# Folding the query and key weights of a second attention, and moving work between engines in a quantised feed-forward

**Profiler page.** The page is one execution under the profiler, slowest core; times in us unless marked ns, Lnnn a source line. Parts: engine busy times, 40 slices in busy tenths (PEclk is TensorE's granted clock), DMA queues, the critical chain, the costliest instruction groups (busy, mean ns, idle before and its releaser), DMA issues. The chain is left out here.

```text
span 981.0 us, 24067 instructions
## 1 busy us (share of the span) xinstructions
PE 878.5 (90%) x7058; PEld 726.3 (74%) x7074; DVE 626.2 (64%) x2222; ACT 683.5 (70%) x1880; POOL 525.1 (54%) x992
## 2 busy tenths in 40 slices
PE   4899999999999999999995999979999776777775
PEld 4798889999888999889984455559999763444443
DVE  2566566666666666666665455356666756898894
ACT  3787777877787777877775555545555325999996
POOL 2655535555455544555444222745444834888885
PEclk9999999999999999999998899989999887999998
DMA  8100000000000000400000000001101000000001
GB/s 218 46 23 23 0 21 21 21 12 9 21 21 21 0 21 21 136 14 0 1 2 22 1 1 0 1 22 34 32 32 32 1 1 1 23 22 32 30 23 44
DMA packets 26537, 24.76 MB, mean 25 GB/s; under 512 B 5248, under 2 KB 25856, under 8 KB 26496
## 3 DMA queue, kind: packets, MB, share of 16 engines
q1 hardware_dynamic: 26208, 24.26, 8.1%
q10 hardware_dynamic: 288, 0.00, 0.0%
HBM read 20.06 MB, written 4.19 MB: 25 GB/s over the span
## 5 line engine op out<-in xcount | busy, mean ns | idle before, releaser
L383 POOL TENSOR_SCALAR probs<-probs,rowinv 128x128 f32<-128x128 f32 x256 | 96.0, 375 | 162.5 <-DVE rowinv L553 161.1
L458 ACT ACTIVATE probs<-probs,negmax 128x256 f32<-128x256 f32 x256 | 127.6, 498 | 0.0
L384 POOL TENSOR_SCALAR probs<-probs,rowinv 128x256 f32<-128x256 f32 x256 | 123.4, 482 | 0.0
L699 PE MATMUL bank<-ident,probs 128*128 128x128 f32 x768 | 107.1, 275 | 0.8 <-POOL probs L384 0.8
L547 DVE CUSTOM_DVE_ANT_0 probs<-bank,mask 128x256 f32<-128x256 f32 x256 | 107.4, 420 | 0.0
L686 PE MATMUL bank<-k_sb,q_sb 64*128 64x256 f32 (+1 forms) x1024 | 103.7, 343 | 3.0 <-ACT q_sb L449 2.3
L553 DVE RECIPROCAL rowinv<-rowsum 128x4 f32<-128x4 f32 x128 | 22.5, 175 | 128.8 <-ACT probs L458 128.8
L456 ACT ACTIVATE probs<-probs,negmax 128x128 f32<-128x128 f32 x256 | 100.5, 392 | 2.1 <-DVE negmax L547 2.1
L686 PEld LDWEIGHTS bank<-k_sb,q_sb 64*128 64x128 f32 x1024 | 87.5, 191 | 18.0 <-issue 11.6
L713 PE MATMUL bank<-probsT,v_sb 128*64 128x256 f32 (+1 forms) x1024 | 97.3, 332 | 1.3 <-DVE probsT L557 1.3
L545 DVE CUSTOM_DVE_ANT_0 probs<-bank,mask 128x128 f32<-128x128 f32 x256 | 73.3, 286 | 27.8 <-PE bank L686 26.7
(11 more groups left out here) (230 smaller groups left out, 2578.0 us busy)
## 6 DMA issues: line engine op xcount, KB each, us to landing
x_all<-in_x_dram SPq DMA_DIRECT2D x16, 256.0 KB, 2.8
ctx_sb<-in_ctx_dram SPq DMA_DIRECT2D x16, 256.0 KB, 2.9
ctx<-in_ctx_dram SPq DMA_DIRECT2D x16, 256.0 KB, 2.6
out_dram<-x_all SPq DMA_DIRECT2D x16, 256.0 KB, 2.1
raw<-in_L_xattn_W_q_dram SPq DMA_DIRECT2D x1, 1024.0 KB, 7.4
raw<-in_L_xattn_W_o_dram SPq DMA_DIRECT2D x1, 1024.0 KB, 10.1
raw<-in_L_ffn_w_gate_dram SPq DMA_DIRECT2D x1, 1024.0 KB, 7.6
raw<-in_L_ffn_w_up_dram SPq DMA_DIRECT2D x1, 1024.0 KB, 10.4
```

What stands on the lines that cost most here:

```text
L383: pool.tensor_scalar(probs[:, r, 0:P], probs[:, r, 0:P], rowinv[:, r, 0:1], 1.0, ALU.mult, ALU.mult)
L384: pool.tensor_scalar(probs[:, r, P:BLK], probs[:, r, P:BLK], rowinv[:, r, 1:2], 1.0, ALU.mult, ALU.mult).then_inc(norm_done, 1)
L458: act.activation(probs[:, r, P:BLK], probs[:, r, P:BLK], ACT.Exp, bias=negmax[:, r, 1:2], scale=-1.0, accum_out=rowsum[:, r, 1:2]).then_in ...
L699: i = pe.transpose(pT_bank[h][:, n * P:(n + 1) * P], probs[:, r, c:c + P], ident[:, :])
```

**Timings so far.**

| | us |
|---|---|
| time of the kernel, median | 984.67 |
| the profiled execution, time / span | 982.83 / 981.0 |
| busy: PE / DVE / ACT / POOL | 878.5 / 626.2 / 683.5 / 525.1 |
| 12 us inside stage 3 (728 to 740): PE / DVE / ACT / POOL busy | 12.00 / 7.61 / 5.44 / 6.07 |
| 40 us at the end of stage 3 (760 to 800): the same | 30.13 / 29.49 / 14.18 / 29.61 |
| 40 us inside stage 4 (880 to 920): the same | 29.88 / 36.00 / 36.93 / 35.31 |
| granted TensorE clock, of full speed: 690 to 760 / 760 to 800 / 800 to 840 / 840 to 960 | 1.00 / 0.87 / 0.79 / 1.00 |

**Task.**

```python
# x, ctx: (16, 256, 256) f32. Four residual stages:
x = x + tanh(g_xattn[0]) * L0_xattn(layernorm(x), ctx)   # stage 1: 16 heads, causal
x = x + tanh(g_ffn[0])   * L0_ffn(layernorm(x))          # stage 2: low rank, gelu
x = x + tanh(g_xattn[1]) * L1_xattn(layernorm(x), ctx)   # stage 3
x = x + tanh(g_ffn[1])   * L1_ffn(layernorm(x))          # stage 4

def L1_xattn(q_in, k_v, Wq, bq, Wk, bk, Wv, bv):         # one head of width 256
    q = q_in @ Wq + bq; k = k_v @ Wk + bk; v = k_v @ Wv + bv
    attn = softmax(einsum('bid,bjd->bij', q, k) * 256 ** -0.5)
    return einsum('bij,bjd->bid', attn, v)

def L1_ffn(x, w_gate, w_up, w_down):                     # 256 -> 1024 -> 256
    # act_quant: each row rounded to 127 steps of its largest magnitude
    # weight_quant: each weight rounded to -1, 0 or 1 times the mean magnitude
    return bitlinear(silu(bitlinear(x, w_gate)) * bitlinear(x, w_up), w_down)
```

**Modification.** In stage 3, Wq and Wk are multiplied once, in the first step of stage 2, and the scores are then a product of (x times the folded weight) with the context itself; the bias terms are kept as a row dot product of the normalised x with a vector (`rowW`). k is no longer formed. VectorE takes q's low part ahead of x's and c's, adds the residual one step later, and does the limiting of the weights. The gate is put on v. In stage 4 the normalisation of x goes from ScalarE to GpSimd, the offset of rounding is taken off by ScalarE while it copies the transposes out, the transposes read f32, the operations on two halves become one on two banks, and the loop is written out.

```diff
 # weights: Wq and Wk are folded into one 256x256 product, inside stage 2
-        w3 = [tuple(sb(n + part, [P, KD, D], F32R) for part in "HL") for n in ("wq3", "wk3", "wv3")]
+        wqkH, wqkL = (sb(n, [P, KD, D], F32R) for n in ("wqkH", "wqkL"))
+        wv3H, wv3L = (sb(n, [P, KD, D], F32R) for n in ("wv3H", "wv3L"))
+                def turn_weights():
+                    for w, done in ((0, w3_in[0]), (1, w3_in[1])):
+                        pe.wait_ge(done, 16)
+                        for j in range(KD):
+                            for m in range(KD):
+                                i = pe.transpose(y_bank[w][:, j * D + m * P:j * D + (m + 1) * P],
+                                                 w3R[w][:, m, j * P:(j + 1) * P], ident[:, :])
+                        i.then_inc(u_T, 1)
+
+                def fold_weights():
+                    pe.wait_ge(u_qT, 1)
+                    pe.wait_ge(u_kT, 2)
+                    for m in range(KD):
+                        for j in range(KD):
+                            i = pe.matmul(qq_bank[:, m * D:(m + 1) * D], wqT[:, j, m * P:(m + 1) * P], wkT[:, j, :],
+                                          start=(j == 0), stop=(j == KD - 1))
+                    i.then_inc(u_mm, 1)
+                    for j in range(KD):
+                        pe.matmul(y_bank[0][:, 0:D], bkB[:, j, :], wqT[:, j, :], start=(j == 0), stop=(j == KD - 1))
...
                         if f == 2 and inside(c0, k + 1, NC):
                             turn(c0 + k + 1)
+                            if isinstance(c0, int) and c0 + k == -1:
+                                turn_weights()
                         if f == 7 and inside(c0, k + 1, NC):
                             down1(c0 + k + 1)
+                            if isinstance(c0, int) and c0 + k == -1:
+                                fold_weights()
 # ScalarE, stage 2, chunk -1
                     if isinstance(c0, int) and c0 + k == -1:
+                        act.wait_ge(u_mm, 1)
+                        act.activation(flat(wqkH), qq_bank[:, :], ACT.Copy).then_inc(u_high, 1)
+                        high_part(act, THIRD)
                         magnitudes(act, 2, ternary[2])
 # GpSimd, stage 3
-                    if isinstance(b0, int) and b0 > 0 and k >= 1:
-
-                        w = ternary[k - 1]
-                        pool.tensor_scalar(w[:, :], w[:, :], -1.0, 1.0, ALU.max, ALU.min).then_inc(t_clip, 1)
 # VectorE, stage 3, the new order of one step
+                    if inside(b0, k - 1, NB):
+                        dve.wait_ge(m_bias, nth(b))
+                        dve.wait_ge(a_o, nth(TB * b))
+                        dve.wait_ge(a_inv, nth(b))
...
+                    if inside(b0, k, NB):
+                        dve.wait_ge(a_exp, nth(TB * (b + 1)))
+                        dve.wait_ge(a_res, nth(TB * b))
+                        dve.reciprocal(ainv[:, :], asum[:, :]).then_inc(a_inv, 1)
+                    if inside(b0, k + 1, NB):
+                        low_biased(KD * (b + 1), a_qH, aqL, q_b, keyT, aqH, a_qL)
                     if inside(b0, k + 2, NB):
                         dve.wait_ge(a_xTH, nth(b + 3))
                         low(axL[:, par, :, :], halves(xT_b), axH[:, par, :, :], a_xTL)
                         dve.wait_ge(a_cTH, nth(b + 3))
                         low(acL[:, par, :, :], halves(cT_b), acH[:, par, :, :], a_cTL)
...
-                        low_biased(KD * (b + 1), a_kH, akL, k_b, bkT, akH, a_kL)
-                        low_biased(KD * (b + 1), a_qH, aqL, q_b, bqT, aqH, a_qL)
...
+                        dve.tensor_tensor(anm[:, :], aneg[:, :], au[:, 1 - par, :], ALU.subtract).then_inc(a_max, 1)
...
+                        dve.scalar_tensor_tensor(out=abias[:, :], in0=anm[:, :], scalar=SCALE, in1=ausc[:, 1 - par, :],
+                                                 op0=ALU.mult, op1=ALU.add).then_inc(a_bias, 1)
+                    if isinstance(b0, int) and b0 > 0 and k <= 3:
+                        w = ternary[k - 1]
+                        dve.tensor_scalar(w[:, :], w[:, :], -1.0, 1.0, ALU.max, ALU.min).then_inc(t_clip, 1)
+                    if inside(b0, k + 3, NB):
+                        dve.wait_ge(m_xn, nth(b + 4))
+                        dve.wait_ge(a_u, nth(TB * (b + 3)))
+                        for t in range(TB):
+                            dve.scalar_tensor_tensor(out=adot[:, t, :], in0=mxn[:, t, :], scalar=1.0, in1=rowW[:, :], op0=ALU.mult,
+                                                     op1=ALU.mult, accum_out=au[:, 1 - par, t:t + 1]).then_inc(a_u, 1)
...
+                        dve.tensor_scalar(au[:, 1 - par, :], au[:, 1 - par, :], rowC[:, 0:1], None, ALU.add).then_inc(a_row, 1)
...
+                        dve.tensor_scalar(ausc[:, 1 - par, :], au[:, 1 - par, :], SCALE, None, ALU.mult).then_inc(a_row, 1)
 # TensorE, stage 3
-                        rows(k_b, w3[1], acH[:, nxt, :, :], acL[:, nxt, :, :], a_k)
+                        rows(q_b, (wqkH, wqkL), axH[:, nxt, :, :], axL[:, nxt, :, :], a_q)
...
-                        rows(q_b, w3[0], axH[:, nxt, :, :], axL[:, nxt, :, :], a_q)
...
+                        by_token(s_bank3[nxt], aqH, aqL, acH[:, nxt, :, :], acL[:, nxt, :, :], a_s)
                     if inside(b0, k, NB):
                         pe.wait_ge(a_pTs, nth(b + 1))
...
-                        by_token(s_b, aqH, aqL, akH, akL, a_s)
 # stage 4: the loop
-        def loop4(eng, step):
-
-            for k in range(-4, 2):
-                step(0, k)
-            with eng.Fori(0, (NT - 8) // 4) as it:
-                for k in range(2, 6):
-                    step(it * 4, k)
-            for k in range(2, 10):
-                step(NT - 8, k)
+        def loop4(step):
+            for i in range(-5, NT + 3):
+                step(i)
 # GpSimd, stage 4: x's normalisation comes in, zhq and zxq go
+                        pool.tensor_scalar(zxn[:, n % 4, :], x_all[:, n, :], zrs[:, 0:1], 0.0, ALU.mult, ALU.add).then_inc(z_xm, 1)
...
+                        pool.tensor_scalar(zxn[:, n % 4, :], zxn[:, n % 4, :], znm[:, 0:1], 1.0, ALU.add, ALU.mult).then_inc(z_xn, 1)
...
-                        pool.tensor_scalar(zhq[:, k % 2, :], zh[:, k % 2, :], -ROUND, 1.0, ALU.add, ALU.mult).then_inc(z_hb, 1)
...
-                        pool.tensor_scalar(zxq[:, :], zxn[:, par, :], -ROUND, 1.0, ALU.add, ALU.mult).then_inc(z_qb, 1)
 # ScalarE, stage 4
+                        act.activation(zxT[:, n % 2, :, :], xq_bank[:, 0:D].rearrange("p (k n) -> p k n", k=KD), ACT.Copy,
+                                       bias=-ROUND).then_inc(z_xTs, 1)
...
+                        act.activation(zg[:, :, :], g_banks, ACT.Silu, scale=zdeq[:, n % 3, 0:1]).then_inc(z_silu, 1)
...
+                        act.activation(zhT[:, n % 2, :, :], chunks(hT_banks), ACT.Copy, bias=-ROUND).then_inc(z_hTs, 1)
...
-                        act.activation(zxn[:, par, :], x_all[:, i + 3, :], ACT.Identity, scale=zrs[:, par:par + 1],
-                                       bias=znm[:, par:par + 1]).then_inc(z_xn, 1)
 # VectorE, stage 4
-                        dve.tensor_copy(zxT[:, :, :], xq_bank[:, 0:P].bitcast(BF16).rearrange("p (k n) -> p k n", k=KD)).then_inc(z_xTs, 1)
...
+                        dve.scalar_tensor_tensor(out=zh[:, n % 2, :].rearrange("p (h m) -> p h m", h=2), in0=u_banks,
+                                                 scalar=zdeq[:, n % 3, 1:2], in1=zg[:, :, :], op0=ALU.mult, op1=ALU.mult).then_inc(z_h2, 1)
 # TensorE, stage 4: the transposes read f32, not bf16
+                            m = pe.transpose(xq_bank[:, j * P:(j + 1) * P], zxn[:, n % 4, j * P:(j + 1) * P], ident[:, :])
...
+                            m = pe.transpose(hT_banks[:, j // 4, (j % 4) * P:(j % 4 + 1) * P], zh[:, n % 2, j * P:(j + 1) * P], ident[:, :])
```

More of the change, by code:

```diff
@@ L60, in sem @@
             return whole.enter_context(nc.semaphore(name))
[L62 removed]
+        banks = whole.enter_context(nc.psum_tensor("banks", [P, 8, 512], F32))
+        bank = [banks[:, i, :] for i in range(8)]
         x_all = sb("x_all", [P, NT, D])
@@ L96, in flamingo @@
         biases_scaled = sem("biases_scaled")
+        u_T, u_qT, u_kT, u_mm, u_vec, u_high, u_low, u_vecs = (sem(n) for n in (
+            "u_T", "u_qT", "u_kT", "u_mm", "u_vec", "u_high", "u_low", "u_vecs"))
         const_done, const_bf16 = sem("const_done"), sem("const_bf16")
@@ L781, in flamingo @@
         fqH, fqL = (sb(n, [P, CH], F32R, p2) for n in ("fqH", "fqL"))
+        wqT, wkT = (sb(n, [P, KD, D], F32, p2) for n in ("wqT", "wkT"))
+        bkB = sb("bkB", [P, KD, P], F32, p2)
         x_bank, p_bank, h_bank, qq_bank, y_bank = bank[0:2], bank[2], bank[3:5], bank[5], bank[6:8]
@@ L925, in down2 @@
                         pe.wait_ge(f_qL, nth(c))
+                        if isinstance(c, int) and c == 0:
+                            pe.wait_ge(u_low, 1)
                     for g in (f, f + 1):
@@ L942, in up2 @@
```

(145 more changed lines are left out.)

267 lines of the change are left out of this document (113 added, 154 removed).

**After the run.** Faster: a run takes 4.6% less time than it did.

The kernel took 939.4 us after the change (median of four, 938.28 to 941.95), against 984.65 before: a ratio of 0.9543, with a 95% interval of 0.9521 to 0.9564, or 45 us less. The profiled execution took 941.95 us with a span of 940.1.

The account below looks back on a forecast made before the run. TensorE was taken to pace stage 3, GpSimd's limiting its end, three engines near 90% busy stage 4. Sum: 984.7 - 17 - 3 - 9 + 3 - 8 + 1 = 951.7 us; predicted 951.5, 8 in 10 between 938 and 966.

Parts of the forecast that it names:

- The end of stage 3: End of stage 3: limiting on VectorE frees its held 128x2 operation; 38 us to stage 4 becomes 29, 9 us less.
- Thirteen batches of stage 3: Stage 3 batches: without k's 12 matmuls TensorE loses 1.4 us; 1.3 us saved a batch, 17 us over 13.
- The start of stage 3: Start of stage 3: one k product at a low clock and two weight splits go, 3 us less.
- Folding in stage 2: First step of stage 2: products, copies and two more ScalarE copies ahead of the first gelu, 3 us more.
- Stage 4: Stage 4: a tile falls from 4.55 to 4.3 us, 8 us less over 32 tiles; filling a deeper pipeline, 1 us more.
- The way to the other side: Stage 3 batches stretch to 9.5 us, stage 4 tiles take 4.7 us; ends at 992 us; chance of slower 0.03.

**Why the prediction was right in direction, and where its sizes were off.**

The main cause of the 45 us is three separate gains. With the limiting of the weights alone moved from GpSimd to VectorE the kernel before fell by 14.0 us, because VectorE's small operations, and TensorE behind them, were no longer held for about 6 us at a time. With the old stage 4 put back into the kernel after, 13 us were lost. What lies between those two kernels, folding Wq and Wk with the new order in stage 3, took the time from 968.23 to 950.02 us, 18.2 us. The forecast was 951.5 us with a range of 938 to 966; 939.4 lies at its lower edge, because two terms were too small: the end of stage 3 by 9 us and stage 4 by 6. Misses the other way, in the batches and at the start of stage 3, took 4 to 5 us of that back, so the total is closer than its terms.

**The end of stage 3 (forecast 9 us less, measured 18).** This is the term that was furthest off. The mechanism was read rightly: GpSimd's 7.08 us limiting held VectorE's 128x2 bias for 6.14 us, until 780.51 us, where the limiting ended at 780.48. But the length without the hold was put at 29 us. With the limiting alone moved, the stretch took 22.8 us in place of 37.9, and with k's products gone too 20.0. So the hold, counted as 9, cost 15.1 us. The forecast named one held operation, and a second, the gate's 128x2 product, was held for 5.76 us behind the next limiting; and TensorE's clock fell to a mean of 0.79 in the stretch, where it stayed at 1.00 in both kernels without the hold, which made the same products 5.9 us longer (25.24 us busy against 19.33). The other 2.8 us are k's products in the last batches: the sum counted 13 batches and gave these none.

The Trainium skill (SBUF — State Buffer, Who interferes with whom) says that VectorE and GpSimd share one port pair under an exclusive lock: whoever issues first has it for the whole instruction, and the other is blocked fully, not slowed. By that rule, the trace agrees where the held operation takes one tensor and a scalar: the bias and the gate (6.14 and 5.76 us) each ended within 0.05 us of the end of a limiting. A two-tensor difference in the run with the limiting back on GpSimd was let go after 4.43 us, inside one, and the same difference a batch later ran at 0.16 us inside another, 5.0 us after its start. There the traces differ from a lock that is kept for the whole operation.

**Thirteen batches of stage 3 (forecast 17 us less, measured 14).** k's 12 matmuls are gone and the dot product stands on VectorE, as forecast, and a batch fell from 8.70 to 7.62 us. VectorE's load was no obstacle: the forecast wrote 6.5 us a batch (its own terms, 7.61 us in 12 less 0.87 plus 1.5, give 6.1), and 80.06 us in 99 are 6.2. The 8.70 less 1.41 that TensorE had to lose leave 7.29. Of the other 0.33 us, 0.30 are waits for q's low part: in these 13 batches the scores start 0.42 us on the mean behind v's last product, where products follow each other 0.12 us apart, and always just after q's low part ends. ScalarE's high part (0.84 us) and VectorE's low part (0.88 us) of q follow each other and end 2.1 us after q's last product starts, and the transposes and v's product fill 2.0 of it, in some batches less. In the kernel before the product with the values lay there as well; the change put the scores ahead of it. The forecast did not look at which of VectorE's operations TensorE would wait for. A run with the scores behind the product with the values again was not made. The order on VectorE keeps the wait small: with the low parts of x and the context put ahead of q's, the kernel took 951.01 us, 14 us more, and TensorE waited 12.6 us for q's low part in 13 batches where it had waited 1.8 by the same view. Most of what folding gives depends on that order.

**The start of stage 3 (forecast 3 us less, measured 1.4, and 1.6 to 1.8 in three other traces with the same code there).** The weight splits are gone there, but VectorE's first dot product stands ahead of the second batch's statistics, and TensorE waited 4.54 us for GpSimd's normalised x, where it had waited 3.63.

**Folding in stage 2 (forecast 3 us more, measured 2.5 in the profiled execution and 1.3 in the four other traces).** So the cost was put too high. The first gelu comes 1.8 us later, counted from the stage's first transposes, behind the folded product and the copies added on ScalarE; part of that is won back before the stage ends.

**Stage 4 (forecast 8 us less and 1 more for the fill, measured 14.6 less in the trace and 1.5 more; 13 by the run).** The forecast took 4.3 us a tile from a balance of three nearly full engines; it became 4.13, from one row maximum of h to the next. (The 0.46 us that it gave ScalarE's new copy is not in the rows that it names; the copy took 0.39.) What it missed is that the tile before was long by waits as much as by full engines. The largest on TensorE, 850 to 950 us in the kernel before (waiter, line, releaser: us in total, times, longest):

```profile
PE bank L1350 <- DVE zxT L1319: 19.3, 21, 1.3
```

These are the wide products waiting for VectorE's copy of the transposed x, which went to ScalarE; VectorE's wait for GpSimd's small product (5.5 us in 22 tiles before) went too. With a copy of x put back on VectorE the kernel took 947.65 us, 10 us more. That points to the copy's move as the largest part of the stage's gain, but does not measure it: the copy put back takes 0.43 us, and the old one took 0.28. The fill costs more than the 1.5 us between the two traces, for the old stage 4 starts sooner behind the new stage 3: from the last residual adds to the first silu it is 9.9 us with the old stage 4 there, and 13.0 with the new one, 3 us where 1 was forecast. Writing the loop out alone gave 2 us. How the rest divides between the single operations over two banks and the wait on GpSimd was not tried.

**The way to the other side** (a slow loop of VectorE and GpSimd in stage 3, a tile of 4.7 us, 992 us in all) did not come about: TensorE was busy for 97.15 of 99 us in stage 3.

**What to carry to other kernels.**

Before a long GpSimd operation is put beside VectorE's chain, look at whether any short VectorE operation in its shadow grows to its length; the cost is then not the operation's own time but the stop of whoever waits, and the lower clock behind it. The runs here show this at the end of a stage, where little is left to overlap with; what it costs in the middle of one was not tried. When products on TensorE are removed or put in another order, list what still lies between a product and the one that needs its result by way of ScalarE and VectorE: those operands must be made first, or the wait takes the gain. Where several engines are near 90% busy, move work off the one the others wait for, and check by moving one operation back.

**What the runs showed of the hardware.**

- Held operations: VectorE's 128x2 operations on one tensor and a scalar, 0.17 to 0.23 us elsewhere, took 6.14, 5.76, 1.57 and 7.02 us beside GpSimd's limiting, and each ended where a limiting ended. One on two tensors took 4.43 us in place of 0.16 and was let go 4.5 us after the limiting had started; two more, 5.0 us into another limiting, took 0.16. A reciprocal over 128x2 in SBUF took its usual 0.17 us at 781.59, inside one, and so did the low parts, which read PSUM (0.69 us at 787.59).
- GpSimd's limiting of 128x2048 (bf16 in and out, maximum and minimum) took 7.08 us. Its rounding of as many elements in stage 2 (f32 in, bf16 out, addition and multiplication) took 1.90 us, and VectorE's limiting 0.69.
